# Experts and third stage in a newly planned order, with packed keys and values and a one-instruction residual

## What was changed

In the **experts**, `hidden` is split into `hidden` and `hidden_gate`, `silus` into `hidden_silu` and `gate_silu2`, `hidden_biases` into `hidden_bias` and `gate_bias2`, each with a semaphore of its own; the loops over `g` give way to a written-out order of calls on every engine, and the filler matmuls inside go.

In the **third stage** keys and values are packed: one instruction of GpSimd (`keys_values`) writes both, 8 heads wide, since a feature row of the lower half of the partitions belongs to one of the first 8 heads, and one of the upper half to one of the last 8. `scores2` and `values2` multiply half by half, with 64 rows of contraction, each half into a PSUM bank of its own. All probabilities are scaled by one instruction of GpSimd. The residual is one instruction of VectorE that reads the output from PSUM, scales it and adds `xres`; its bias is already added by `keep_residual` in the first stage. Keys and values have four buffers, the maxima, reciprocals and scaled probabilities two each. The order of the calls is new on all engines.

```diff
             def keep_residual(b):
                 wait(pool, ev["x1_ok"], b + 1)
-                nc.gpsimd.tensor_copy(xres[:, b, :], x1[:, :]).then_inc(ev["x1_kept"], 1)
+                nc.gpsimd.tensor_scalar(xres[:, b, :], x1[:, :], gate_bias[:, 1, b:b + 1], None,
+                                        ALU.add).then_inc(ev["x1_kept"], 1)
...
-        s2_ps_of = [bank(0, TT, HS), bank(6, TT, HS)]
+        s2_ps_of = [ps[:, n:n + HC, 0:TT * P] for n in (6, 2)]
+        v2w_ps = ps[:, 4:4 + HC, 0:D]
+        p2T_ps = bank(1, HC, T)
+        y2_ps = bank(0, T)
...
+            def keys_values(b):
+                wait(pool, ev["v2w_mm"], b - 3)
                 if first(b):
-                    pool.wait_ge(v2_ok, 1)
...
+                    pool.wait_ge(ev["v2_ok"], 1)
+                pairs = kv_t[:, b, :, :].unsqueeze(2).broadcast_to([P, 2, HPC, S])
+                nc.gpsimd.tensor_tensor(kv_of[b % 4], pairs, mask_r.unsqueeze(1).unsqueeze(3).broadcast_to([P, 2, HPC, S]),
+                                        ALU.mult).then_inc(ev["kv_ok"], 1)
 
             def probs2(b):
...
+                wait(pool, ev["rsum2_ok"], b + 1)
+                made, used, scale = (x.rearrange("p i q -> p (i q)") for x in (p2_of[b % 2], e2_of[b % 2], rsum2_of[b % 2]))
+                nc.gpsimd.tensor_tensor(by_head(made), by_head(used), scale.unsqueeze(2).broadcast_to([P, TT * H, S]),
+                                        ALU.mult).then_inc(ev["p2_ok"], 1)
...
+            def scores2(b):
+                wait(pe, ev["kv_ok"], b + 1)
+                wait(pe, ev["s2b_ok"], b - 1)
+                for i in range(TT):
+                    for c in range(HC):
+                        j, at = slice(c * JC, (c + 1) * JC), slice(i * P, (i + 1) * P)
+                        ins = mm(s2_ps_of[b % 2][:, c, at], q_all[j, b, at], kv_of[b % 4][j, 0, :, :])
+                ins.then_inc(ev["s2_mm"], 1)
...
+            def values2(b):
+                wait(pe, ev["v2w_ok"], b)
+                for c in range(HC):
+                    j = slice(c * JC, (c + 1) * JC)
+                    ins = mm(v2w_ps[:, c, :], kv_of[b % 4][j, 1, :, :], part("c_wo")[j])
+                ins.then_inc(ev["v2w_mm"], 1)
+
+            def outputs2(b):
+                wait(pe, ev["p2T_ok"], b + 1)
+                wait(pe, ev["xo_ok"], b)
+                for c in range(HC):
+                    ins = mm(y2_ps, v2w[:, c, :], p2_t[:, c, :], c == 0, c == HC - 1)
+                ins.then_inc(ev["y2_mm"], 1)
...
+            def residual2(b):
+                wait(dve, ev["y2_mm"], b + 1)
+                xs = xres[:, b, :]
+                v.scalar_tensor_tensor(out=xs, in0=y2_ps, scalar=mod[:, 5, b:b + 1], in1=xs,
+                                       op0=ALU.mult, op1=ALU.add).then_inc(ev["xo_ok"], 1)
```

More of the change, by code:

```diff
@@ L510, in _ @@
+            probs2(2)
+            probs2(3)
+            keys_values(6)
+            for t in range(6, 18):
                 slot2(t)
@@ L741, in exps2 @@
-            def exps2(b):
-                for i in range(TT):
-                    shifted, used, made = halves2[i]
-                    wait(act, f[shifted], b + 1)
-                    wait(act, f[used], b - 1)
-                    nc.scalar.activation(e2_of[b % 2][:, i, :], s2_rows[:, i, :], ACT.Exp).then_inc(f[made], 1)
+                wait(act, ev["v2w_mm"], b + 1)
+                wait(act, ev["y2_mm"], b)
+                nc.scalar.copy(v2w[:, :, :], v2w_ps).then_inc(ev["v2w_ok"], 1)
             def slot2(t):
-                if exists(t - 3):
-                    gated_outputs2(t - 3)
@@ L760, in _ @@
+            exps2_second(2)
+            for t in range(3, 15):
+                slot2(t)
+            values2_copy(13)
+            probs2_copy(13)
+            exps2_first(15)
+            exps2_second(15)
+            values2_copy(14)
+            probs2_copy(14)
+            values2_copy(15)
+            probs2_copy(15)
         @block.tensor
@@ new lines, in scores2, with probs2_to_rows @@
+            def scores2(b):
[6 more added lines that the diff above has]
+                ins.then_inc(ev["s2_mm"], 1)
+            def probs2_to_rows(b):
+                wait(pe, ev["p2_ok"], b + 1)
+                for c in range(HC):
+                    for i in range(TT):
+                        ins = flip(p2T_ps[:, c, i * P:(i + 1) * P], p2_of[b % 2][:, i, c * P:(c + 1) * P])
+                ins.then_inc(ev["p2T_mm"], 1)
@@ L1202, in _ @@
-            for t in range(0, LAST2 + 1):
-                slot2(t)
+            hidden(0)
+            hidden(1)
+            hidden_gate(0)
+            hidden_gate(1)
+            hidden(2)
+            hidden_gate(2)
+            hidden_to_rows(0)
+            hidden_gate(3)
+            hidden(3)
+            hidden_to_rows(1)
+            hidden_product(0)
+            hidden_to_rows(2)
+            hidden_product(1)
+            to_slots(0)
+            hidden_to_rows(3)
+            hidden_product(2)
@@ new lines, in _ @@
+            to_slots(1)
+            hidden_product(3)
+            to_slots(2)
+            to_slots(3)
+            keys_product()
+            values_product()
+            keep_warm(3, 6)
+            scores2(0)
+            scores2(1)
+            keep_warm(1, 0)
+            scores2(2)
+            values2(0)
+            keep_warm(3, 0)
+            scores2(3)
+            probs2_to_rows(0)
+            values2(1)
+            for t in range(3, 15):
+                slot2(t)
+            outputs2(12)
@@ L1666 @@
+            shifted2_second(3)
+            residual2(0)
+            reciprocals2(2)
+            maxima2(4)
+            for t in range(4, 16):
+                slot2(t)
+            sums2(15)
+            reciprocals2(15)
+            residual2(13)
+            residual2(14)
+            residual2(15)
 def kernel(**inputs):
```

419 lines of the change are left out of this document (208 added, 211 removed).

## What the kernel has to compute

```python
h = _layernorm(os, e_ln_g[None, :, None, :], e_ln_b[None, :, None, :])
u = silu(einsum('besd,edf->besf', h, e_W1) + e_b1)
g = silu(einsum('besd,edf->besf', h, e_Wg) + e_bg)
y = einsum('besf,efd->besd', u * g, e_W2) + e_b2
o = o + y.reshape(Bx, NS, D)
out = _mha(x, o, o, c_Wq, c_bq, c_Wk, c_bk, c_Wv, c_bv, c_Wo, c_bo)   # 16 heads of 8 features, 16 keys
...
x = x + gb * out
```

## The kernel as it stood

| | |
|---|---|
| median of 3 runs | 237.8 us (237.37 to 238.11) |
| the profiled execution | 237.91 us, its span 236.1 us |
| busy: TensorE, VectorE, ScalarE, GpSimd | 225.0, 179.5, 136.4, 102.3 us |
| share of the span | 95%, 76%, 58%, 43% |
| experts | about 163 to 183 us of the span |
| third stage | from about 183 us to the end |

### Profiler output for the unedited kernel

The page is one execution under the profiler, slowest core; times in us unless marked ns, Lnnn a source line. Parts: engine busy times, 40 slices in busy tenths (PEclk is TensorE's granted clock), DMA queues, the critical chain, the costliest instruction groups (busy, mean ns, idle before and its releaser), DMA issues.

```text
span 236.1 us, 5607 instructions
## 1 busy us (share of the span) xinstructions
PE 225.0 (95%) x1886; PEld 183.4 (78%) x1886; DVE 179.5 (76%) x634; ACT 136.4 (58%) x344; POOL 102.3 (43%) x204
## 2 busy tenths in 40 slices
PE   8999899999999999999999989999999989999983
PEld 8877687788889889888877867666557878888862
DVE  2775888987898898889678988534652799999970
ACT  2335247556746754765574656785554177777762
POOL 3312643463363344434314442000000389999972
PEclk9999999999999999999999999999999999999999
DMA  6699987957784595596447993000000002111111
GB/s 213 205 347 370 355 330 276 332 192 281 251 315 166 190 329 210 200 339 222 192 153 237 222 315 166 0 4 0 3 1 3 0 0 69 46 46 47 46 67 44
DMA packets 16156, 40.04 MB, mean 170 GB/s; under 512 B 1792, under 2 KB 3968, under 8 KB 14592
## 3 DMA queue, kind: packets, MB, share of 16 engines
q1 hardware_dynamic: 16128, 39.69, 48.5%
HBM read 20.71 MB, written 2.10 MB: 97 GB/s over the span
## 4 chain that ended last, share of the span: by engine, by line
PE 76%; DVE 8%; DMA 5%; ACT 3%; issue 3%; POOL 2%; SPq 1%; POOLq 0%; ACTq 0%; DVEq 0%
PE ps L763 61%; PE ps L766 15%; DMA x_in<-x_tok 3%; DMA sw<-setup_w 2%; SPq L344 1%; DVE sth L1222 1%; DVE st L1222 1%; DVE work L1321 1%; POOL rsh L392 1%; DVE ug L1609 1%; DVE work L1295 1%; DVE work L1641 1%; DVE work L1241 1%; DVE mx L1281 1%; ACT work L538 1%
## 5 line engine op out<-in xcount | busy, mean ns | idle before, releaser
L763 PE MATMUL ps<-work,sw 128*128 128x256 f32 x192 | 48.9, 387 | 0.2 <-DVE work L1241 0.2
L766 PE MATMUL ps<-sw,work 128*128 128x128 f32 x258 | 42.0, 275 | 2.3 <-DVE work L1658 0.8
L766 PEld LDWEIGHTS ps<-sw,work 128*128 128x128 f32 x258 | 31.5, 141 | 12.1 <-ACT work L538 2.1
L763 PEld LDWEIGHTS ps<-work,sw 128*128 128x128 f32 x192 | 34.0, 190 | 6.3 <-issue 1.9
L399 POOL TENSOR_TENSOR xres<-xres,gate_bias 128x256 f32<-128x256 f32 x16 | 9.8, 614 | 42.9 <-DVE work L1321 42.9
L538 ACT ACTIVATE work<-ps,rsh 128x128 f32<-128x128 f32 x32 | 10.0, 364 | 25.2 <-POOL rsh L392 25.0
L390 POOL TENSOR_TENSOR ve<-mv,eps 128x2 f32<-128x2 f32 x33 | 6.6, 201 | 40.9 <-DVE mv L1227 33.2
L392 POOL TENSOR_TENSOR rs<-ve,half_neg 128x2 f32<-128x2 f32 x33 | 23.0, 698 | 2.6
L763 PE MATMUL ps<-w,sw 128*32 128x256 f32 (+1 forms) x384 | 21.4, 348 | 0.5 <-DMA w<-p 0.2
L475 POOL TENSOR_TENSOR work<-k_t,sw 128x256 f32<-128x256 f32 x16 | 9.8, 616 | 24.4 <-DVE k_t L1625 23.7
L515 ACT ACTIVATE work<-ps,mod 128x256 f32<-128x256 f32 x16 | 9.0, 564 | 16.5 <-PE ps L763 12.4
(11 more groups left out here) (136 smaller groups left out, 524.1 us busy)
## 6 DMA issues: line engine op xcount, KB each, us to landing
w<-p SPq DMA_DIRECT2D x64, 257.5 KB, 2.7
w<-e_w SPq DMA_DIRECT2D x6, 1024.0 KB, 6.6
wg<-e_wg SPq DMA_DIRECT2D x4, 1024.0 KB, 5.2
out<-xres SPq DMA_DIRECT2D x16, 128.0 KB, 1.7
w<-e_w SPq DMA_DIRECT2D x1, 1280.0 KB, 9.3
xres<-x_feat SPq DMA_DIRECT2D x2, 512.0 KB, 5.8
xres<-x_feat SPq DMA_DIRECT2D x1, 1024.0 KB, 7.2
x_in<-e_b SPq DMA_DIRECT2D x4, 256.0 KB, 5.3
```

What stands on the lines that cost most here:

```text
L763: return nc.tensor.matmul(dst, lhs, rhs, start=first, stop=last)
L766: return nc.tensor.transpose(dst, src, ident)
```

## Timing with the edit

Faster: a run takes 2.5% less time than it did.

| | before | after |
|---|---|---|
| median of the runs | 237.86 us (237.37 to 238.11, 4 runs) | 231.90 us (231.54 to 232.33, 4 runs) |
| span of the profiled execution | 236.1 us | 230.0 us |
| ratio | | 0.9753, 95% interval 0.9729 to 0.9776 |

What follows compares the result with a forecast made beforehand. TensorE was read as busiest, with VectorE, TensorE and GpSimd all at their limit in the third stage. Terms -4.2 - 1.8 - 1.55 + 0.1 = -7.45 us gave a predicted median of 230.4 us, range 228.0 to 233.8.

Steps and rivals of the forecast that it cites:

- the kept residual: First stage: GpSimd's copy becomes a per-partition scalar addition, 0 to 0.2 us more each, 16 times; counted as 0.1 us lost.
- The bound of 616 ns: First stage: GpSimd's addition for the residual takes at most 616 ns, at least the copy's 398.
- the cover: First stage, steady slots: the square root's result is used a good while later; 0.1 us for two uncovered places.
- The worst case of 3.5: First stage: at most 16 x 0.2 = 3.5 us lost if the cover were gone everywhere.
- Experts: Experts' stage: new order without filler starts the keys product at about 14.9 us instead of 18.94; gain 4.0.
- the plan: Experts' stage: steps laid out from trace durations, a group of transposes 0.43 us, keys product at about 14.9 us.
- rival 3: Experts: strict engine order gives back the gain, 0.6 in each of four rounds; 232.8 us, chance 0.08.
- Third stage: First maxima to last sums: VectorE's slot 2.54 us, 40.0 us instead of 41.8; gain 1.8.
- side by side: Third stage, TensorE: the array's two halves run together; scores 0.43 us, values 0.22, slot 1.94 instead of 2.58.
- Tail: Last sums to end of span: a new chain of 7.4 to 7.5 us instead of 9.1; gain 1.55.
- the 0.7 of pushing back: Tail: wide copy delayed 0.7 us since sample 14's outputs wait for sample 13's addition, sharing one PSUM bank.
- rival 2: TensorE's granted clock falls without filler, costing 1.35 us per slot; 246.6 us with 12 slots, chance 0.05.

Runs made afterwards that it cites:

- e3: Changed kernel with the experts in the order of the kernel before, filler matmuls included; 236.79 us, ratio 0.9955 to the kernel before.
- e4: Changed kernel with the experts in the order of the kernel before, without filler matmuls; 234.75 us, ratio 0.9876 to the kernel before.
- e8: Changed kernel with one VectorE sum over 512 elements in place of two over 256 per third-stage slot; 230.89 us, ratio 0.9706.
- e5: Changed kernel with both halves of scores and values on the same half of the array, results wrong; 239.66 and 238.49 us.
- e6: Changed kernel with the plain copy in the first stage, GpSimd adding the bias in the experts' stage; 230.17 us, ratio 0.9686.
- e2: Changed kernel with the first stage's bias added by a two-input GpSimd instruction; 230.12 us, ratio 0.9675 to the kernel before.
- e11: Changed kernel with GpSimd's inner root ahead of the bias operation from the first stage's slot loop on; 230.89 us, ratio 0.9694.

## Looking back

### Why the prediction was right, and where it was not

- **The first stage: the term that failed.** The sum had +0.1 for the kept residual; it measured +2.29 from the first residual on (+1.91 in positions). Two steps of it were wrong. The bound of 616 ns came from the two-input form, and the operation is the one with a scalar per partition: 935. And the earlier trace rows adds up what TensorE waits today; it doesn't say how much later the root may come before it is felt. In the steady slots the cover held as forecast, at 0.0 us; the ramp and the last slots are where it didn't: 1.12 and 1.2 to 1.4 instead of 0.1 for both. The worst case of 3.5 rested on the same wrong bound of 0.2 each; with 935 ns for 398 it is 8.6.
- **Experts: right, 0.5 too high.** 3.5 instead of 4.0; e3 and e4 show that the order brings it and not the missing filler. The mis-sized term of the plan is the group of transposes, 0.59 us to the next work and not the 0.43 that I took from the third stage. The stretch on to the maxima took 3.08 instead of 3.0. The sign that I named for rival 3, the keys product after 179, came (180.53) without rival 3, because the first stage moved it: a mark in absolute time was a bad test.
- **Third stage: right in mechanism, undersized.** 2.95 instead of 1.8. VectorE sets the slot, as e8 shows, at 2.47 instead of 2.54: the residual takes 0.30 and not 0.41 from start to start (and the two subtractions, now apart, 0.66 for 0.61). I had taken 481 ns from an instruction that VectorE starts after waiting; at the end of the kernel, where it also waits, the residual takes 0.48 too, and 0.38 in the full queue. That is 0.7 us over ten steps (24.70 for 25.4), and the ramp brings 0.5 (sixth sums at 14.12 for 14.6 after the first maxima).
- **TensorE: side by side, as forecast, but not idle.** I expected 0.5 us of slack per slot; its pieces and their waits fill the slot, and in e5 they need 0.45 more than their sum. The excess is 0.10 to 0.13 us at each of the four pieces, at the two where the array's division changes behind them as at the two where it stays. I named the rule of the Trainium skill ("TensorEngine Tiling (Array Packing)", Key Properties) that changing the tiling mode drains the engine; no run here shows a price for such a change, and what makes the excess stays open. The margin between the two engines is at least 0.05 (e8), and 0.10 by a slot of e8 in which TensorE waits for nobody (2.37 from scores to scores, 200.66 to 203.03), not the 0.6 that I wrote.
- **Tail: right in size, wrong in one term.** 1.49 for 1.55. The terms that I listed add up to 7.35 without the 0.7 of pushing back and to 8.05 with it, not to 7.4 or 7.5 with it. The push did not come: GpSimd's last probabilities were there at 224.71, the last transposes started at 224.95 and the wide copy at 225.59.
- **Clock: rival 2 did not come.** 1.00 through experts and slots. In e6 alone it read 0.81 between 181 and 190 us, after a stretch (163 to 181) in which TensorE was busy 16.36 of 18 us, and the ramp of the slots was 1 us longer there. Why it fell there is open: it stayed at 1.00 in the changed kernel (busy 14.68 of 15.43) and in e4 (14.59 of 18.82).
- **Luck.** The total is only 1.4 us off because the misses have two signs: first stage and experts gave 2.4 us less than forecast together, the third stage 1.15 more.

### What to carry to other kernels

Before you price an operation on a helper engine at nothing, find in the trace the instruction queued behind it, and when that one's input was ready: here, near 92 us, the moments for the inner root were there at 92.00 and GpSimd came to them at 92.57, and one swap of two calls gives back two thirds of the loss, all of it behind the ramp. Take a duration from a row of the same form, not only of the same shape, and from one in the same situation: after a wait or in a full queue. Look at the ramp and the last slots apart, since that is where cover is missing that the steady slots have.

### What the runs showed of the hardware

- GpSimd, 128 x 256 f32: copy 398 ns, two-input sum 613, sum with a scalar per partition 935; two-input with 512 outputs 1059.
- VectorE's L1346 takes 338 ns, and 377 in e2 and 392 in the changed kernel, where GpSimd's bias operation runs beside it. In e11, where that operation comes after the root, L1346 is at 338 again.
- Eight matmuls of the scores with 64 rows each: 0.55 us to the next work on two halves of the array, 0.99 on one. Their eight weight loads: 0.52 and 0.96.
- VectorE's residual from PSUM: 0.48 us after a wait, 0.38 behind other work.
